# A two-layer graph network on one core: one mask of four made on ScalarE, and another order of strip ends, opening, transfers and last phase

**Profiler page.** The page is one execution under the profiler, slowest core; times in us unless marked ns, Lnnn a source line. Parts: engine busy times, 40 slices in busy tenths (PEclk is TensorE's granted clock), DMA queues, the critical chain, the costliest instruction groups (busy, mean ns, idle before and its releaser), DMA issues.

```text
span 1237.9 us, 18368 instructions
## 1 busy us (share of the span) xinstructions
PE 1149.6 (93%) x7252; PEld 488.2 (39%) x7252; DVE 1046.5 (85%) x569; ACT 792.6 (64%) x1312; POOL 15.4 (1%) x32
## 2 busy tenths in 40 slices
PE   1889998999899989999999999998999899989998
PEld 0333343334333433443344434443444344544443
DVE  3459979998989799979988888889888988788776
ACT  1456746776676657665766666666666666658774
POOL 2000000000000000000000000000000000000000
PEclk9999989999999999999999999999999999999999
DMA  8579978998899689968987888788877887258784
GB/s 342 171 249 341 398 253 307 364 386 288 302 370 380 235 285 371 352 236 289 342 312 252 292 305 279 249 284 291 291 263 238 312 277 247 103 194 320 261 301 164
DMA packets 64068, 355.75 MB, mean 287 GB/s; under 512 B 8752, under 2 KB 9776, under 8 KB 31216
## 3 DMA queue, kind: packets, MB, share of 16 engines
q1 hardware_dynamic: 61376, 351.69, 80.6%
q0 software_dynamic: 560, 1.84, 0.5%
q10 hardware_dynamic: 2048, 1.05, 0.3%
HBM read 312.05 MB, written 41.42 MB: 286 GB/s over the span
## 4 chain that ended last, share of the span: by engine, by line
PE 68%; DVE 12%; ACT 8%; DMA 5%; issue 5%; ACTq 2%; POOL 1%; DVEq 0%; POOLq 0%
PE l L409 23%; PE tot L374 8%; PE part L424 7%; PE rank_a L387 7%; PE rank_b L387 6%; DMA mask<-before 5%; ACT code L617 5%; PE part L567 4%; DVE deg_acc L863 3%; DVE mask L850 3%; PE rank_a L567 2%; PE rank_b L567 2%; ACTq L607 2%; PE e L439 1%; PE e L446 1%
## 5 line engine op out<-in xcount | busy, mean ns | idle before, releaser
L409 PE MATMUL l<-adj,h_all 128*64 128x512 f32 x2048 | 531.0, 598 | 0.0
L863 DVE TENSOR_TENSOR deg_acc<-deg_acc,adj 128x4096 f32<-128x4096 f32 x115 | 507.8, 4416 | 0.0
L850 DVE TENSOR_SCALAR mask<-adj 128x4096 bf16<-128x4096 f32 x128 | 293.2, 2291 | 76.3 <-PE rank_b L387 59.7
L617 ACT ACTIVATE code<-rank_b 128x512 uint8<-128x512 f32 x300 | 179.7, 599 | 129.4 <-PE rank_b L387 82.7
L387 PE MATMUL rank_a<-mask,here 128*64 128x512 bf16 x1024 | 202.0, 390 | 22.7 <-DMA mask<-before 9.5
L387 PE MATMUL rank_b<-mask,here 128*64 128x512 bf16 x1024 | 199.2, 384 | 7.6 <-ACT code L617 2.7
L617 ACT ACTIVATE code<-rank_a 128x512 uint8<-128x512 f32 x300 | 178.3, 594 | 39.7 <-PE rank_a L387 39.0
L614 ACT ACTIVATE w_direct<-rank_b 128x512 int16<-128x512 f32 x212 | 126.6, 597 | 90.7 <-PE rank_b L387 81.8
L409 PEld LDWEIGHTS l<-adj,h_all 128*64 128x64 f32 x2048 | 146.9, 138 | 81.6 <-issue 14.1
L374 PE MATMUL tot<-mask,later 128*64 128x512 bf16 x1024 | 136.3, 389 | 31.8 <-POOLq L352 20.6
L387 PEld LDWEIGHTS rank_b<-mask,here 128*64 128x64 bf16 x1024 | 58.9, 109 | 220.1 <-ACT code L617 112.2
(11 more groups left out here) (109 smaller groups left out, 489.4 us busy)
## 6 DMA issues: line engine op xcount, KB each, us to landing
adj<-adj_t SPq DMA_DIRECT2D x256, 1024.0 KB, 6.2
codes<-code SPq DMA_DIRECT2D x75, 512.0 KB, 7.9
adj<-codes SPq DMA_DIRECT2D x75, 512.0 KB, 4.6
mask<-before ACTq DMA_DIRECT2D x256, 4.0 KB
adj_v<-rows_t SPq DMA_DIRECT2D x8, 256.0 KB, 8.1
x_all<-x_t SPq DMA_DIRECT2D x3, 512.0 KB, 17.8
out_t<-t_a POOLq DMA_DIRECT2D x4, 256.0 KB, 3.3
out_t<-t_c POOLq DMA_DIRECT2D x3, 256.0 KB, 3.3
```

What stands on the lines that cost most here:

```text
L409: ins = nc.tensor.matmul(l0_ps[halves[c], :], h_all[:, place(tau), :], adj[:, n % SLOTS, cols], start=tau == 0, stop=True, skip_group_chec ...
L617: nc.scalar.activation(code[:, stored_index(n) % RING, k, chunks[c]], rank_ps[c][:], ACT.Relu).then_inc(relu_done, 1)
L850: nc.vector.tensor_scalar(mask[:, n % RING].rearrange("p k i -> p (k i)"), adj[:, n % SLOTS, :], 0.0, None, ALU.not_equal).then_inc(mask_r ...
L863: nc.vector.tensor_tensor(deg_acc[:], deg_acc[:], adj[:, n % SLOTS, :], ALU.add).then_inc(deg_added, 1)
```

**Timings so far.**

| | before |
|---|---|
| time, median of 3 runs (lowest, highest) | 1237.28 us (1235.81, 1239.63) |
| profiled execution: own time, span | 1239.74 us, 1237.9 us |
| busy share PE, DVE, ACT | 93%, 85%, 64% |
| granted TensorE clock, mean | 0.991 |
| DMA, mean over the span | 287 GB/s |
| PE waits for `mask` of DVE L850, whole span | 10.3 us in 7 waits |
| PE waits for decoded codes of DVE L994 | 4.9 + 1.2 us in 7 waits |
| PE busy, 1000 to 1238 us | 227.80 us |

**Reference program.**

```python
h   = maximum(norm(x), 0)
deg = sum(adj, axis=1, keepdims=True)
x   = x + concatenate([h, adj @ h / (deg + 1)], -1) @ W.T
h   = maximum(norm(x), 0)
support = h @ weight
mask = (adj != 0)
rank = cumsum(mask, axis=1)
deg  = rank[:, -1:]
k    = minimum(deg, 100)
pos  = rank - (deg - k)
w    = mask * where(pos > 0, 0.5 ** (k - pos), 0)
x    = x + w @ support + bias
```

**Patch.** ScalarE makes the mask of every group's fourth tile, as a mark of zeros: `Abs_reciprocal_sqrt` with a scale and a bias gives a large value at 0 and a tiny one elsewhere; the constant matrices of that tile have their signs and units turned, and biases in the relu and in the copy of the totals repair the sums. VectorE makes the other three. The small transfer of totals moves from ScalarE's queue to SyncE's, which also stores codes; the load of a group moves from SyncE's to ScalarE's, whole instead of in halves, behind the group's last relu. TensorE sums the first 3 groups for the degrees instead of 5, and VectorE the others. The opening starts with products in place of ranks, with fewer constants awaited; the norm of `x` is reordered and takes its root from `Abs_reciprocal_sqrt`. Strip-end steps move, mostly earlier. Transposes use the transpose form. One more group is used at once (54, and 74 stored), and the codes get nine places in place of four, of which the first are free before the main loop ends.

```diff
--- before.py
+++ after.py
-HALVES = 2
+OWN_TILE = GROUP - 1
...
-PE_SUMS = 5
-SQUARES_FROM = 2
...
+PE_SUMS = 3
 SUPPORTS_AT = 10
 DVE_SHARE = 2560
-DIRECT_GROUPS = (0, 2, 4, 6, 8, 10, 11, 12)
+ZERO_VALUE = 2.0 ** 43
+ZERO_SCALE = 2.0 ** 96
+ZERO_BIAS = 2.0 ** -86
+CODE_SLOTS = 9
+DVE_DECODES = (0, 1, 2, 3, 6, 7)
+ACT_DECODES = (4, 5)
+DIRECT_GROUPS = (0, 2, 4, 6, 8, 10, 12, 12)
...
+            def load(n):
+                sp.dma_start(adj[:, n % SLOTS, :], adj_groups[n]).then_inc(adj_in[n % SLOTS], 16)
+            def load_x(q):
+                t0, t1 = pieces[q]
                 sp.dma_start(x_all[:, t0:t1, :], x_t[:, t0:t1, :]).then_inc(x_in[q], 16)
-                if q < SLOTS:
-                    for half in range(HALVES):
-                        load(q, half)
-            sp.wait_ge(consts, 1)
+            load_x(0)
+            load_x(1)
+            load_x(2)
+            load(0)
+            load_x(3)
+            load(1)
+            load_x(4)
+            load(2)
+            load(3)
...
+            def put_before(n):
+                sp.wait_ge(before_ready, n + 1)
+                for c in range(2):
+                    row = F * c + n % groups * GROUP
+                    sp.dma_start(mask[0:1, n % RING, :, chunks[c]], before[row:row + GROUP, n % RING, :]
+                                 ).then_inc(before_in[n % RING], 16)
...
+            put_before(0)
+            for n in range(total):
+                s, g = divmod(n, groups)
+                if n + 1 < total:
+                    put_before(n + 1)
+                if s and g == SUPPORTS_AT:
                     first_supports(s - 1)
-                if n % groups == groups // 2:
+                if g == groups // 2:
...
+                if m == 1:
+                    sp.wait_ge(deg_ready, strips)
+                elif 2 <= m < 7:
+                    last = total - SLOTS + (0, 1, 2, 2, 3)[m - 2]
+                    sp.wait_ge(mask_ready, last + 1)
+                    sp.wait_ge(zeros_ready, last + 1)
+                    sp.wait_ge(deg_added, last + 1 - PE_SUMS)
+                    sp.wait_ge(l0_done, last + 1)
...
+            for matrix, unit in ((here, 1.0), (here_z, -1.0 / ZERO_VALUE)):
+                link(nc.gpsimd.memset(matrix[:], -unit))
+                link(nc.gpsimd.memset(matrix[0:1, :], -1.0))
+                link(nc.gpsimd.affine_select(out=matrix[:], in_=matrix[:], compare_op=ALU.is_gt, fill=0.0, base=0,
+                                             pattern=[[1, P]], channel_multiplier=-1))
+                diagonal(matrix[:], MAX_NEIGH * unit, 0)
...
+            nc.gpsimd.nop().then_inc(consts, 1)
...
+                    matrix = later_z if k == OWN_TILE else later
...
-                    ins = nc.tensor.matmul(e0_ps[:, in_pair(t)], nodes[:, t:t + 2, :].rearrange("p t f -> p (t f)"), ident[:],
-                                           start=True, stop=True)
+                    ins = nc.tensor.transpose(e0_ps[:, in_pair(t)], nodes[:, t:t + 2, :].rearrange("p t f -> p (t f)"), ident[:])
...
-            end_at = {(0, 0): [end_degree], (0, 2): [end_agg], (2, 3): [end_h1t], (3, 1): [end_support, end_own]}
-            early_at = {(13, 0): [end_ht], (14, 0): [end_linear]}
+            end_at = {(0, 0): [end_agg], (2, 0): [end_h1t], (2, 2): [end_support], (2, 3): [end_own]}
+            early_at = {(12, 1): [end_ht], (13, 1): [end_linear], (15, 2): [end_degree]}
             pe.wait_ge(consts, 1)
+            nc.tensor.matmul(e0_ps[:, 0:1], here[:], below[:], start=True, stop=True).then_inc(rank_bias_ps, 1)
             totals(0)
+            l0(0, 0)
+            l0(0, 1)
+            for k in range(GROUP):
+                rank(0, k, 0)
+                rank(0, k, 1)
+                if k + 2 < GROUP:
+                    l0(0, k + 2)
+                if k == 1:
+                    totals(1)
+            pe.wait_ge(consts, 2)
...
+                totals_at = 2 if n < PE_SUMS else -1
+                if n + 1 < total and totals_at < 0:
                     totals(n + 1)
...
-            end_late = {0: [end_agg], 7: [end_h1t], 9: [end_support, end_own]}
+            end_late = {4: [end_h1t], 6: [end_support, end_own]}
...
-            def put_before(n):
-                act.wait_ge(before_ready, n + 1)
-                for c in range(2):
-                    row = F * c + n % groups * GROUP
-                    act.dma_start(mask[0:1, n % RING, :, chunks[c]], before[row:row + GROUP, n % RING, :]
-                                  ).then_inc(before_in[n % RING], 16)
+                nc.scalar.activation(before[:, n % RING, :], tot_ps[:], ACT.Identity, bias=before_bias[:, 0:1]
+                                     ).then_inc(before_ready, 1)
+            def find_zeros(n):
+                act.wait_ge(adj_in[n % SLOTS], 16 * (n // SLOTS + 1))
+                if n >= RING:
+                    act.wait_ge(rank_done, 2 * GROUP * (n - RING + 1))
+                nc.scalar.activation(mask[:, n % RING, OWN_TILE, :], adj[:, n % SLOTS, OWN_TILE * STRIP:],
+                                     ACT.Abs_reciprocal_sqrt, scale=ZERO_SCALE, bias=ZERO_BIAS).then_inc(zeros_ready, 1)
+            def load(n):
+                old = n - SLOTS
+                act.wait_ge(zeros_ready, old + 1)
+                act.wait_ge(mask_ready, old + 1)
+                if old >= PE_SUMS:
+                    act.wait_ge(deg_added, old + 1 - PE_SUMS)
+                act.wait_ge(l0_done, old + 1)
+                act.dma_start(adj[:, n % SLOTS, :], adj_groups[n]).then_inc(adj_in[n % SLOTS], 16)
...
-                    nc.scalar.activation(code[:, stored_index(n) % RING, k, chunks[c]], rank_ps[c][:], ACT.Relu
+                    bias = rank_bias[:, 0:1] if k == OWN_TILE else 0.0
+                    nc.scalar.activation(code[:, stored_index(n) % RING, k, chunks[c]], rank_ps[c][:], ACT.Relu, bias=bias
                                          ).then_inc(relu_done, 1)
...
-            end_at = {(0, 1): [partial_copy], (0, 2): [rank_v_copy], (2, 0): [x1_std], (3, 0): [h1t_copy],
-                      (3, 2): [support_hi], (4, 0): [support_lo, own_copy]}
-            early_at = {(13, 2): [ht_copy]}
-            squares_at = {(1, 0): 2, (2, 1): 3, (4, 1): 4}
-            x_std_at = {(0, 1): 1, (1, 2): 2, (3, 1): 3, (5, 1): 4}
+                act.wait_ge(var_ready, q + 1)
+                nc.scalar.activation(piece_st[:, 5, pieces[q][0]:pieces[q][1]], piece_st[:, 3, pieces[q][0]:pieces[q][1]],
+                                     ACT.Abs_reciprocal_sqrt).then_inc(std_ready, 1)
+            end_at = {(0, 1): [partial_copy], (0, 2): [rank_v_copy], (1, 1): [x1_std], (2, 1): [h1t_copy],
+                      (2, 3): [support_hi], (3, 1): [support_lo, own_copy]}
+            early_at = {(12, 3): [ht_copy]}
+            squares_at = {(0, 3): 3, (2, 0): 4}
+            x_std_at = {(1, 3): 3, (2, 2): 4}
...
+            piece_squares(0)
+            piece_squares(1)
             piece_std(0)
+            piece_std(1)
+            find_zeros(0)
+            piece_squares(2)
+            act.wait_ge(biases_ready, 2)
             fetch_before(0)
-            put_before(0)
+            find_zeros(1)
+            piece_std(2)
...
+                fetch_at = (2, 1) if 1 <= n < PE_SUMS else (1, 1) if n == 0 else (0, -1)
...
-                    if k == 0 and n + 1 < total:
-                        put_before(n + 1)
+                    if k == 0 and n + 2 < total:
+                        find_zeros(n + 2)
...
+                if n + SLOTS < total:
+                    load(n + SLOTS)
...
-            end_late = {6: [x1_std], 9: [h1t_copy], 11: [support_hi], 13: [support_lo, own_copy]}
+            end_late = {4: [x1_std], 5: [h1t_copy], 8: [support_hi], 9: [support_lo, own_copy]}
...
-                nc.vector.tensor_scalar(mask[:, n % RING].rearrange("p k i -> p (k i)"), adj[:, n % SLOTS, :], 0.0, None,
-                                        ALU.not_equal).then_inc(mask_ready, 1)
...
+            piece_centre(0)
+            piece_centre(1)
+            piece_variance(0)
+            piece_variance(1)
+            piece_h(0)
             masks(0)
-            piece_h(0)
+            biases()
+            piece_h(1)
+            piece_centre(2)
             masks(1)
-            piece_statistics(1)
-            piece_h(1)
+            piece_variance(2)
+            piece_centre(3)
+            piece_h(2)
             masks(2)
-            piece_statistics(2)
-            piece_variance(2)
-            piece_h(2)
+            piece_variance(3)
+            piece_centre(4)
+            piece_h(3)
             masks(3)
-            piece_statistics(3)
-            piece_variance(3)
+            piece_variance(4)
             masks(4)
-            piece_h(3)
-            masks(5)
-            piece_statistics(4)
-            row_sums(5)
-            piece_variance(4)
-            masks(6)
             piece_h(4)
-            masks(7)
-            row_sums(6)
```

(151 more changed lines are left out.)

207 lines of the change are left out of this document (85 added, 122 removed).

**Predicted.** TensorE was taken to bound the main loop, with VectorE close behind where codes are stored. Gains of 10 + 25 + 5 - 2 = 38 us were to bring 1237 us to 1200 us, range 1165 to 1236.

**After the run.** The edit cost 3.4% of the run time.

The changed kernel takes 1280.28 us (median of 4; before 1238.32 us in the same comparison), 1.034 times the kernel before, 95% interval 1.031 to 1.037: slower by about 42 us where 38 us less was forecast. The span of its profiled execution is 1275.0 us, the granted clock 0.989 (before 0.991).

What follows compares the result with a forecast made beforehand.

Steps and rivals of the forecast that it cites:

- stays nearly as it is: Ordinary group of the main loop: time nearly unchanged, perhaps a little longer for the load that ScalarE now issues.
- even trade: ScalarE, each group: a 1024-column mask instruction of 1.02 us takes the place of issuing two small transfers, 1.19 us.
- The rival: Stored groups: totals queue behind a 512 KB code, or late loads hold ScalarE; 1 us in each of 74, 1273 us; slower 0.13.
- VectorE's relief: VectorE's mask of three tiles: 0.57 us less a group, 73 us over 128 groups, little of it on the path.
- The gains at the edges: Opening 10 us, strip ends with small stalls 25 us, last phase 5 us, against 2 us for extra row sums: 38 us off.
- opening: Start of the kernel: products in the gap, fewer constants and two groups fewer summed on TensorE take off 10 us.
- strip ends: Seven strip ends: the 15.8 us wait for the first layer's norm and some small stalls around it go, 25 us together.
- The last phase: End of the kernel: it starts sooner and its waits shrink, 5 us off.

**Why the prediction was wrong.**

**The main cause.** The small transfers that carry each group's totals to the next group's ranks were moved into the queue that stores the codes, behind a code, and the loads were moved behind the last relu of a group; so the totals land later than TensorE needs them. With only the masks put back on VectorE and these transfers left moved, the kernel took 1264.9 us; with the transfers back too, 1207.7 us: 57 us. ScalarE's mask adds the other 15 us up to 1280 us. Everything else in the change gains about 33 us (1241.1 to 1207.7 us). So, undone in this order, 1241 - 33 + 57 + 15 = 1280 us.

**The step that failed** is that an ordinary group "stays nearly as it is". In the two stored groups looked at it went from 6.68 to 7.70 us, and TensorE's wait for the totals went from 9.5 to 72.0 us over the span. The forecast saw that ScalarE was rid of 1.19 us of issuing in exchange for a mask of about 1.02 us, and took it for an even trade. It did not ask when the totals must land: in the kernel before they land just as they are needed, so that 14 of TensorE's waits were for them already. In these runs what came ahead of them in their queue, and a load issued later, was paid by TensorE.

**Two parts of it, separated.** The DMA records of the traces show when the totals land. The table has the median time from the end of ScalarE's copy of the totals to the end of the last packet of the small transfers, over the stored groups from the fifth of a strip on:

| kernel | us to landing | time |
|---|---|---|
| before | 5.2 | 1238.3 us |
| changed | 7.3 | 1280.3 us |
| masks back on VectorE, transfers moved | 7.3 | 1264.9 us |
| the same, codes issued behind the totals | 6.4 | 1228.5 us |
| masks and transfers back | 5.0 | 1207.7 us |
| the same, loads issued later, queues as before | 6.4 | 1227.7 us |

In the kernel with masks and transfers back the ranks start 5.9 us after the copy ends (230.90 and 236.79 us in its trace), so totals that land at 7.3 us are late by more than 1 us. Issuing a code behind the totals in the same queue returns 0.9 us of landing and 36 of the 57 us; the 21 us left are about what later loads cost alone on the kernel of 1207.7 us (20 us), with the same 6.4 us to landing. In the changed kernel, with ScalarE's mask, the order returned 23 us (1280.3 to 1257.25 us). With the loads early the order weighs less on the landing: a code issued just ahead of the totals in ScalarE's queue brought them 0.4 us later (5.4 us). That kernel took 1234.0 us, 26 us more than without the edit; 0.33 us more of issuing on ScalarE for each stored group has a share in this that was not separated.

The Trainium skill, in "DMA: Bandwidth & Descriptors", section "Queues, rings and completion order", says that each DMA engine serves its queues in turn and takes one queue's descriptors in order; the 0.9 us of landing that the order within one queue moved agree with it. The Trainium skill's section "Issuing engines are not separate DMA queues" on the same page says that issuing from several engines saves only the time to issue. Here the codes stored from ScalarE's queue instead of the totals' brought the totals 0.8 us sooner (7.3 to 6.5 us) and the kernel from 1280.3 to 1256.5 us, and the measurement decides; but issuing them behind the totals in the same queue did as much (1257.25 us), so what counted was not to stand behind the code.

**The rival was named and weighed too low.** Totals queuing behind a stored code, or a load that lands late, at 1 us in each of 74 stored groups, were priced at 1273 us, and slower was given 0.13. The price came close partly by luck. Against the kernel with masks and transfers as before, the mean from copy to copy rose by 0.79 us in the stored groups (7.56 to 8.35 us, 69 groups) and by 0.3 us in the groups used at once (8.20 to 8.52 us, 52 groups), which the rival left out.

**VectorE's relief was worth less than ScalarE's mask cost.** VectorE's mask fell from 2.291 to 1.758 us, and its wait for loads rose from 16.4 to 125.7 us. Making the whole mask on VectorE again lowered the time with the transfers moved: 1280 to 1264.9 us, and with the codes issued behind the totals 1257.25 to 1228.5 us. What the relief is worth by itself was not separated.

**ScalarE's mask was an even trade only where its queue was free.** Beside the two issues, with transfers as before, it cost 1336.5 - 1207.7 = 129 us, 1.0 us for each of 128 groups: nearly its whole 1.05 us lies on TensorE's path there. With the codes issued behind the totals it cost 29 us at the first tile of a group and 13 us two tiles later (1241.9 us against 1228.5). With the totals issued by GpSimd and the loads back in SyncE's queue, so that ScalarE issued nothing, the kernel took 1242.05 us with ScalarE's mask and 1241.8 us without: no price shows, but there TensorE waited for the totals with either mask (37.3 and 55.2 us).

**The gains at the edges came, in other shares.** 33 us of 38 came. The markers are these products in the chain of waits: the last of a strip end (strips 1 and 7) and the first behind the last relu, in the kernel before:

```profile
206.53 0.89 PE e L504 x8
...
978.22 1.09 PE e L504 x8
...
1078.12 1.88 PE e L471 x16
```

and in the kernel with masks and transfers as before:

```profile
187.22 1.09 PE e L580 x8
...
940.54 1.09 PE e L580 x8
...
1046.15 1.14 PE e L559 x8
```

The first marker is 19.3 us earlier, of which two tiles of a group (half of 6.68 us) are its new place: opening and first strip end gained 16 us together, where 10 were foreseen for the opening alone. The six strips between the markers gained (978.22 - 206.53) - (940.54 - 187.22) = 18.4 us, so the strip ends brought somewhat less than the 25 us. The last phase gained nothing of its 5 us: from 1078.12 to the end at 1237.9 it took 159.8 us, from 1046.15 to 1205.9 us it took 159.8 us, with one stored group fewer. TensorE's waits for decoded codes did shrink there, from 4.9 + 1.2 us to 2.2 us, but another came that the kernel before does not have there:

```profile
PE e L516 <- DVE t_c L1011: 5.1, 1, 5.1
```

**What to carry to other kernels.**

Before moving a transfer, find the smallest one that a busy engine waits for, and measure when it lands against when it is needed; if there is nothing to spare, keep large transfers out of its queue and issue loads as early as their room is free. When an instruction is to go into the place of another, price both engines' order and what else must move to make room: here the transfers left ScalarE for the mask, and that cost more than all gains (57 us against 33). A bundle that loses can hold parts that win: undoing two of its parts gave 0.974 times the time before.

**What the runs showed beyond that.**

A relu of 128x512 with a per-partition bias took 0.09 us longer than one without, 687 against 597 ns in the changed kernel's page; the copy of the totals shows the same (687 ns with a bias, 597 ns in the kernel with masks and transfers as before), though its function changed too, from Copy to Identity:

```profile
L717 ACT ACTIVATE code<-rank_b 128x512 uint8<-128x512 f32 x222 | 132.5, 597 | 36.1 <-PE rank_b L459 35.1
...
L717 ACT ACTIVATE code<-rank_b,rank_bias 128x512 uint8<-128x512 f32 x74 | 50.8, 687 | 13.3 <-PE rank_b L459 7.7
```

The small transfers, issued by GpSimd in a queue of its own, made the kernel with masks and transfers as before 34 us slower (1207.7 to 1241.8 us), with 55.2 us of waits for them against 8.9.
